# First mixture stage of a hybrid transformer block: who computes the statistics and the normalisation of the next stage's first rows, and when the other row statistics are taken

**Profiler page.** One profiled execution on the slowest core, in us unless ns is written; L12 is line 12 of the kernel. 1 busy time (PEld: TensorE's weight loads), 2 busy tenths in 40 slices (PEclk: granted clock), 3 DMA queues, 4 the chain that ended last, 5 costly groups with the idle time before them and its releaser, 6 DMA issues. The chain is left out here.

```text
span 2196.0 us, 42556 instructions
## 1 busy us (share of the span) xinstructions
PE 2038.9 (93%) x14462; PEld 1551.1 (71%) x14463; DVE 1493.9 (68%) x2757; ACT 1193.5 (54%) x2382; POOL 1435.9 (65%) x952
## 2 busy tenths in 40 slices
PE   7998999999999988898998889888789999999998
PEld 5776546999999635555665556555554489999994
DVE  6777585333333569999999999999976833333335
ACT  5665322222222259999998998889833232222222
POOL 6775003776767229999999999998940057677660
PEclk9999999999999999999899999999889999999999
DMA  7000100000000422332332232332233000000014
GB/s 298 1 0 1 39 1 14 25 24 24 25 24 25 114 66 98 98 98 88 100 106 98 89 100 94 98 94 94 87 142 134 2 22 24 24 25 25 24 23 119
DMA packets 72343, 141.93 MB, mean 65 GB/s; under 512 B 9979, under 2 KB 43773, under 8 KB 70054
## 3 DMA queue, kind: packets, MB, share of 16 engines
q1 hardware_dynamic: 63142, 121.87, 17.1%
q0 software_dynamic: 9088, 18.63, 3.0%
HBM read 123.82 MB, written 16.65 MB: 64 GB/s over the span
## 5 line engine op out<-in xcount | busy, mean ns | idle before, releaser
L2189 POOL TENSOR_TENSOR m_seen<-m_state,experts 128x1024 f32<-128x1024 f32 x256 | 599.9, 2367 | 58.5 <-DVE m_state L2243 52.6
L2243 DVE TENSOR_TENSOR_SCAN m_state<-experts,ps 128x512 f32<-128x512 f32 x448 | 540.7, 1236 | 1.4 <-PE ps L1748 1.2
L1765 PE MATMUL ps<-ident,m_seen 128*128 128x128 f32 x2048 | 282.7, 283 | 33.4 <-POOL m_seen L2189 33.4
L1765 PEld LDWEIGHTS ps<-ident,m_seen 128*128 128x128 f32 x2048 | 246.7, 146 | 72.0 <-POOL m_seen L2189 50.5
L1970 ACT ACTIVATE experts<-delta,experts 128x512 f32<-128x512 f32 x448 | 291.4, 713 | 1.0 <-DVE delta L2269 0.5
L1479 POOL COPY f_weights<-experts 128x1898 f32 x142 | 252.4, 1778 | 26.9 <-issue 26.5
L1309 PE MATMUL ps<-zu,f_weights 128*128 128x128 f32 x1988 | 242.8, 276 | 3.0 <-issue 1.2
L1309 PE MATMUL first_up_ps<-f_xT,f_weights 128*128 128x128 f32 x1988 | 242.8, 276 | 2.8 <-issue 1.1
L1309 PEld LDWEIGHTS ps<-zu,f_weights 128*128 128x128 f32 x1988 | 233.1, 192 | 6.7 <-issue 5.9
L1309 PEld LDWEIGHTS first_up_ps<-f_xT,f_weights 128*128 128x128 f32 x1988 | 233.1, 192 | 6.6 <-issue 5.7
L2223 DVE TENSOR_TENSOR ps<-m_delta_u,ps 128x512 f32<-128x512 f32 x286 | 193.6, 677 | 13.6 <-PE ps L1723 13.2
(11 more groups left out here) (400 smaller groups left out, 3918.7 us busy)
## 6 DMA issues: line engine op xcount, KB each, us to landing
experts<-m_rows SPq DMA_DIRECT2D x144, 512.0 KB, 3.7
experts<-in_experts SPq DMA_DIRECT2D x17, 1461.0 KB, 18.7
tokens<-f_rows SPq DMA_DIRECT2D x8, 512.0 KB, 5.0
f_rows<-expert_out SPq DMA_DIRECT2D x8, 512.0 KB, 7.0
f_cols<-expert_out SPq DMA_DIRECT2D x8, 512.0 KB, 7.2
out<-X SPq DMA_DIRECT2D x4, 512.0 KB, 3.2
X<-in_x SPq DMA_DIRECT2D x4, 448.0 KB, 6.3
f_xin<-tokens,f_take POOLq DMA_INDIRECT x71
```

Of the source, the lines that this page charges most:

```text
L1765: mm = pe.matmul(Y[:, i // 2, at:at + P], seen[:, n % SEEN, h, i * P:(i + 1) * P], ident[:], is_transpose=True, start=(n == 0 and at == 0) ...
L2189: pool.tensor_tensor(seen[:, n % SEEN], state[:, n % RING], c_rep[:, Q % C_RING, n % C_GROUP, :].unsqueeze(1).to_broadcast([P, HALF, SEG]) ...
L2243: dve.tensor_tensor_scan(state[:, n % RING, h, :], decay_, drive_, before_, ALU.mult, ALU.add).then_inc(s_state, 1)
```

**Timings so far.**

| what | before |
|---|---|
| time, median of 3 runs | 2198.83 us (2195.12 to 2200.92) |
| time of the profiled execution | 2197.76 us |
| its span | 2196.0 us |
| PE busy | 2038.9 us (93%) |
| DVE busy | 1493.9 us (68%) |
| ACT busy | 1193.5 us (54%) |
| POOL busy | 1435.9 us (65%) |
| mean granted TensorE clock | 0.978 |

**Task.**

```python
    x = x + _L0_attn_a_ref(_layernorm(x, axis=-1), ...)      # windowed attention
    x = x + _L0_ffn_ref(_layernorm(x, axis=-1), ...)         # mixture of experts, first stage
    x = x + _L0_attn_b_ref(_layernorm(x, axis=-1), ...)      # two state-space layers with a scan
    x = x + _L0_ffn_ref(_layernorm(x, axis=-1), ...)         # mixture of experts, second stage

def _layernorm(x, axis=-1, eps=1e-05):
    m = jnp.mean(x, axis=axis, keepdims=True)
    v = jnp.var(x, axis=axis, keepdims=True)
    return (x - m) / jnp.sqrt(v + eps)

def _L0_ffn_ref(hidden_states, gate_weight, shared_gate_up, shared_down, experts_gate_up, experts_down):
    out = _swiglu(x, shared_gate_up, shared_down)            # the shared expert, for every token
    ...                                                      # two of eight experts per token, weighted by cw
    for e in range(E):
        y = _swiglu(x, experts_gate_up[e], experts_down[e])
        out = out + cw[..., e:e + 1] * y
    return out
```

**Patch.** Three things in the first mixture stage's late groups. The variances of the first 4 tiles (512 rows) and their inverse square roots are computed by GpSimd in a chain of small operations (the function existed inside the state-space stage and is now shared), instead of by VectorE with a square root on ScalarE; the inverse root is a power and one step of refinement. The 4 tiles are normalised by ScalarE (Identity with scale and bias) behind chunk 0 of the last late group, instead of by VectorE in the first one's fourth piece. And VectorE takes `row_sums` of the first 4 tiles where it did, beside piece 1, but those of the other 24 tiles after the last chunk of the last group, instead of beside each piece. The row sums of the last 4 tiles stay at the very end.

```diff
+        def group_statistics(pool, numbers, s_step, s_shift, rows):
+            done = [0]
+            def own(ins):
+                done[0] += 1
+                ins.then_inc(s_step, 1)
+                pool.wait_ge(s_step, done[0])
+            pool.wait_ge(row_summed, rows)
+            at = lambda k: row_stats[:, 0:GROUP, k]
+            minus_half, share, eps, three_halves, low, gap, var, power, rstd_, shift_ = (numbers[:, k, :] for k in range(SHIFT + 1))
+            pool.memset(minus_half, -0.5)
+            pool.memset(share, 1.0 / D)
+            pool.memset(eps, EPS)
+            own(pool.memset(three_halves, 1.5))
+            own(pool.tensor_tensor(low, at(1), at(4), ALU.add))
+            own(pool.tensor_tensor(low, low, minus_half, ALU.mult))
+            own(pool.tensor_tensor(gap, at(1), at(4), ALU.subtract))
...
+            own(pool.tensor_tensor(power, var, minus_half, ALU.pow))
...
+            own(pool.tensor_tensor(rstd_, power, gap, ALU.mult))
+            pool.tensor_tensor(shift_, low, rstd_, ALU.mult).then_inc(s_shift, 1)
...
+                            unsummed = []
                             def combine(first, stop):
...
                                 dve.wait_ge(s_sum, first // COMBINED + 1)
-                                for j in final:
-                                    row_sums(dve, j)
+                                unsummed.extend(final)
+                                if first // COMBINED == 1:
+                                    for j in unsummed[0:GROUP]:
+                                        row_sums(dve, j)
+                                    del unsummed[0:GROUP]
 
                             def beside_late(g, c):
                                 k = (g - LATE_GROUPS[0]) * NC + c - COMBINE_AFTER
                                 if 0 <= k * COMBINED < len(SHARES):
                                     combine(k * COMBINED, (k + 1) * COMBINED)
-                                if n == 0 and k == 2:
-                                    variances(dve, s_first_stats, s_first_var, FIRST_TILES, 1, summed[0] + GROUP)
-                                if n == 0 and k == 3:
-                                    inverses(dve, s_first_std, s_first_rstd, 1, FIRST_TILES)
-                                    dve.wait_ge(s_pre, FIRST_WEIGHTS)
-                                    for t in range(GROUP):
-                                        ins = layernorm(dve, xn[:, t * P:(t + 1) * P], t)
-                                    ins.then_inc(s_first_ln, 1)
+                                if (g, c) == (LATE_GROUPS[-1], NC - 1):
+                                    for j in unsummed:
+                                        row_sums(dve, j)
                             shared(chunk, end, LATE_GROUPS, beside_late)
...
                             def beside_late(g, c):                       # ScalarE
-                                if n == 0 and (g, c) == (LATE_GROUPS[0], NC - 1):
-                                    deviations(act, s_first_var, s_first_std, 1, FIRST_TILES)
+                                if n == 0 and (g, c) == (LATE_GROUPS[1], 0):
+                                    act.wait_ge(s_first_shift, 1)
+                                    act.wait_ge(s_sum, FIRST_SUMMED)
+                                    for t in range(GROUP):
+                                        ins = act.activation(xn[:, t * P:(t + 1) * P], X[:, t * D:(t + 1) * D], ACT.Identity, scale=first_numbers[:, RSTD, t:t + 1], bias=first_numbers[:, SHIFT, t:t + 1])
+                                    ins.then_inc(s_first_ln, 1)
...
                                 pool.memset(scan_xT[:, :, 0:PAD], 0.0).then_inc(s_pads, 1)
+                                group_statistics(pool, first_numbers, s_first_stats, s_first_shift, summed[0] + GROUP)
                                 pool.wait_ge(s_taps, 16)
```

More of the change, by code:

```diff
@@ L51 @@
 COMBINE_AFTER = 4
+FIRST_SUMMED = 2
 MARK = 64
@@ L195, in deviations @@
             act.activation(of(rstd[:]), of(rstd[:]), ACT.Sqrt).then_inc(s_std, 1)
+        RSTD, SHIFT = 8, 9
+        def group_statistics(pool, numbers, s_step, s_shift, rows):
[14 more added lines that the diff above has]
+            own(pool.tensor_tensor(gap, at(1), at(4), ALU.subtract))
+            own(pool.tensor_tensor(gap, gap, minus_half, ALU.mult))
+            own(pool.tensor_tensor(gap, gap, gap, ALU.mult))
+            own(pool.tensor_tensor(var, at(2), at(5), ALU.add))
+            own(pool.tensor_tensor(var, var, share, ALU.mult))
+            own(pool.tensor_tensor(var, var, eps, ALU.add))
+            own(pool.tensor_tensor(var, var, gap, ALU.add))
+            own(pool.tensor_tensor(power, var, minus_half, ALU.pow))
+            own(pool.tensor_tensor(gap, power, power, ALU.mult))
+            own(pool.tensor_tensor(gap, gap, var, ALU.mult))
+            own(pool.tensor_tensor(gap, gap, minus_half, ALU.mult))
+            own(pool.tensor_tensor(gap, gap, three_halves, ALU.add))
+            own(pool.tensor_tensor(rstd_, power, gap, ALU.mult))
+            pool.tensor_tensor(shift_, low, rstd_, ALU.mult).then_inc(s_shift, 1)
         def layernorm(dve, dst, t):
@@ L871, in ffn @@
                     if n == 0:
-                        s_pre, s_pads, s_first_stats, s_first_var, s_first_std, s_first_rstd, s_first_ln, s_first_turn = (
-                            ts(x) for x in ("pre", "pads", "first_stats", "first_var", "first_std", "first_rstd", "first_ln", "first_turn"))
+                        s_pre, s_pads, s_first_stats, s_first_shift, s_first_ln, s_first_turn = (
+                            ts(x) for x in ("pre", "pads", "first_stats", "first_shift", "first_ln", "first_turn"))
+                        first_numbers = tb("first_numbers", [P, SHIFT + 1, GROUP])
                         s_first_cols, s_taps, s_first_conv = ts("first_cols"), ts("taps"), ts("first_conv")
@@ L1627, in mamba @@
                 nth_kept = {x: k for k, x in enumerate(kept)}
-                RSTD, SHIFT = 8, 9
                 GROUP_STATS, GROUP_LN, GROUP_TURN, GROUP_COLS, GROUP_UP = 4, 9, 10, 11, 14
@@ L2144, in drive @@
                             pool.tensor_tensor(dA[:, n % DECAYS], delta_u[:, U % 2], b_rep[:, AWAY.index(n), :].unsqueeze(1).to_broadcast([P, HALF, SEG]), ALU.mult).then_inc(s_away, 1)
[L2146 to L2176, removed]
                         add_input(0)
@@ L2203, in _ @@
                             if U == N_UNITS - 1 and n == GROUP_STATS:
-                                group_statistics()
+                                group_statistics(pool, numbers, s_group, s_group_shift, summed[0] + TILES)
                     @block.vector
```

**Outcome.** The kernel needs nearly the same time, 0.23% less.

The changed kernel takes 2192.00 us (median of 15 runs) where the kernel before, run beside it, takes 2196.61 us (15 runs). The medians are 4.6 us apart. The ratio is 0.9977 with a 95% interval of 0.9970 to 0.9983, which is 5.1 us shorter, with 3.7 to 6.6 us in the interval. The prediction on record was 2194.4 us (2190.6 to 2198.2).

The account below looks back on a forecast made before the run. VectorE's queue was taken to set the pace of TensorE's late groups. At most 5.4 us could be won, less about 1 us for semaphores and mutual delay: 4.4 us saved, giving 2194.4 us, range 2190.6 to 2198.2.

Parts of the forecast that it names:

- The main cause: Late groups: VectorE's queue sets TensorE's pace; TensorE is idle 4.5 us for products that the down matmuls need.
- The ceiling: Last late group's first up to first convolution, 25.98 us: TensorE needs 20.6 us, so at most 5.4 us can be won.
- the stall just ahead of the last group: Ahead of the last group's first up at 759.00 us: it stays, since the first four tiles' row sums do.
- A count that was wrong: Last late group's stretch: VectorE loses 20 row sums of about 0.22 us there and four just before it.
- The allowance: About 1 us taken off the saving for semaphores and for VectorE and GpSimd in each other's way.
- ScalarE in front of the next silu: Last late group: ScalarE normalises until 764.7 us, about 1 us after the silu could begin; the product still meets TensorE.
- The fear of a slower end: GpSimd's chain doubles to 11 us, ScalarE blocks the silu until 770 us, late row sums spill: 2202 us; slower 0.05.
- The table loads: Last late group's stretch: two table loads of 1.28 us leave ScalarE.
- The row sums put off: Behind the last chunk: 24 row sums need 5.2 us and fit VectorE's 6.28 us wait for the last transposes.
- What follows moves up unchanged: After the last late group's stretch: everything later starts earlier and is otherwise unchanged.

**Why the prediction was right, and which of its terms were off.**

**The main cause, shown.** VectorE is freed ahead of the products that TensorE's down matmuls wait for. It had set the pace: from the last late group's first up matmuls to the first convolution it was busy 25.51 of 25.98 us. That stretch took 25.98 us before and 21.03 us after, 4.95 us less, and in it no wait of a down matmul for a product is left. Most of it is the putting off of 24 row sums: with that alone the stretch was 22.50 us (3.48 us less), with the moved statistics and normalisation alone 23.90 us (2.08 us less). The whole kernel became 4.6 us shorter between medians and 5.1 us by the ratio (0.9977, interval 0.9970 to 0.9983); the prediction took off 4.4 us. It counted from a median of 3 executions, 2198.83 us; the median of 15 is 2196.61 us, and most of the distance between 2194.4 us predicted and 2192.00 us measured is that difference.

**The ceiling.** The prediction counted TensorE's 46 wide passes (128x512) at about 0.43 us from start to start and two sets of transposes and took 20.6 us as the least, so at most 5.4 us to win. The stretch reached 21.03 us, within 0.4 us of it. Counted the same way, TensorE's passes began late by 5.3 us in sum before, every time at a down matmul or the pass right behind one; the waits that the profile names are only 3.4 us of it, so the gain is read from the length of the stretch and not from their sum. The prediction also said that the stall just ahead of the last group would stay, as the first four tiles' row sums did: 1.08 us before, 1.08 us after.

**A count that was wrong and did no harm.** The prediction put 20 of the row sums that VectorE loses into the stretch and four just ahead of it. All 24 stood in it, the first four at 759.59 us, and took 5.24 us there. The sum went by TensorE's passes, so it did not change.

**The allowance was mis-sized.** About 1 us was taken off for semaphores and for VectorE and GpSimd in each other's way, which made 4.4 us of 5.4. The stretch lost 0.4 us against the ceiling, not 1 us. Of mutual delay little is to be seen: six of VectorE's combining steps took 1.68 us beside GpSimd's chain and 1.66 us without it, and three operations of GpSimd's chain took 0.28 to 0.33 us instead of 0.20 us. The chain ran from 756.65 to 762.52 us, 5.87 us where 5.5 us were counted and where the same chain took 5.55 us in the state-space stage. The Trainium skill (SBUF — State Buffer, "Who interferes with whom") states that a VectorE instruction with two operands in on-chip memory contends with a GpSimd instruction that reads that memory, and that the later one blocks. The rows agree only in part. The three stretched operations begin while such combining steps run, but most of the chain's operations that ran beside them took the usual 0.20 us, and with the row sums back beside the pieces only one was stretched and the chain took 5.60 us. What stretched them is not shown; the cost is a few tenths of a microsecond.

**ScalarE in front of the next silu.** The prediction let GpSimd's chain end 4.1 us and ScalarE's normalisation 5.7 us behind the last group's first up (763.1 and 764.7 us of the trace before), about 1 us after the next silu could begin, and held that the product would still meet TensorE in time. Its own terms, 757.4 + 5.5 us, give 762.9 us and not 763.1 us. Measured were 4.3 us and 6.0 us (762.52 and 764.20 us, with the first up at 758.20 us). The next silu began at 764.11 us, its product ended at 765.46 us, and TensorE went from the up matmuls to the down matmuls at 765.89 us without idle time. The step was right, but with hardly any room: the weight load for these matmuls had waited 0.29 us for the product. The fear of a slower end, a chain of 11 us, did not come about.

**The table loads.** The prediction named two table loads of 1.28 us that leave ScalarE, without a price of their own. They had none: with a square root and both loads put back into the changed kernel, the stretch was 21.03 us again. Before the change the square root waited until 761.25 us for VectorE's variances, and the second load held the next silu up to 762.76 us:

```profile
761.25 0.21 ACT L195 ACTIVATE rstd<-rstd 128x4 f32<-128x4 f32 x1 [2.37 <-DVE rstd L185]
761.47 1.28 ACT L1162 ACT_TABLE_LOAD   x1
...
762.76 0.60 ACT L1162 ACTIVATE first_gated<-first_up_ps 128x512 f32<-128x512 f32 x1
```

That silu had ended at 763.36 us, and VectorE took its product only at 765.03 us, behind combining steps and the four normalisations. So even there it was VectorE's queue and not the loads that set the product, as far as the trace shows; no run took the loads alone out. The Trainium skill (ScalarE activation tables: per-element evaluation and per-set limits, "What a function is on this engine") states that two functions in different sets are one load of 1283 ns apart; the rows show the same 1.28 us. What a load costs the kernel depends on where it stands.

**The row sums put off.** The prediction gave them 5.2 us inside a wait of 6.28 us. They took 4.74 us and left 1.51 us of it. With another 24 behind them, 4.74 us more of VectorE, the next stage began 2.39 us later, so the hiding place is real and has an end: 1.51 us of VectorE's wait are left, and 0.81 us by which ScalarE ends after VectorE.

**What follows moves up unchanged.** Right for the next step: from the first convolution to the state-space stage 9.74 us before, 9.73 us after. Single executions differ elsewhere by as much as the change is worth: the late groups began between 735.7 and 739.9 us in the six profiled kernels, whose code is the same up to there. From there to the last group's first up they took 20.4 us in three of them and 20.9 to 21.0 us in the other three, the changed kernel among these; in these three VectorE had waited 1.65 to 1.72 us for a transfer ahead of one piece, in the others 1.11 to 1.17 us. And the changed kernel's profiled execution took 840.5 us from the state-space stage's start to the second mixture stage's shared expert, against 838.4 us before and 836.3 us with the table loads put back. What causes that scatter is not shown. So the effect of a few microseconds is read from the stretch that the change touches, or from medians of many runs. With the statistics and the normalisation moved alone the whole kernel measured 0.9998 (0.9985 to 1.0011) of the time before, and only the stretch, in one profiled execution, tells that this is worth 2.1 us.

**What to carry to other kernels.**

Where TensorE waits for products of an engine that also carries side work, see first whether that engine is busy for nearly the whole stretch (here 25.51 of 25.98 us), and count what stands in its queue ahead of each product; side work without a near reader goes where that engine waits anyway, and its size is held against that wait and against who ends last there. TensorE's passes times their cadence (the time from one start to the next) give the ceiling of such a change from the trace before, and it was reached here to 0.4 us. Before moving work off for the sake of a table load, look whether the load stands in idle time: here the two were free where they waited for nobody.

**What the runs showed of the hardware.**

One row sum of a 128x128 tile lasts 0.28 us in the trace, yet four in a row took 0.87 us and 24 took 4.74 us: one starts about 0.2 us after the other, before that one has ended. A chain of 16 GpSimd operations on four numbers a partition, each waiting for the one before, took 5.87 us with its four fills, one power (1.05 us) among them. Most of the others last 0.20 us and start 0.28 us apart. The variances alone took VectorE about 0.8 us before (square root and inverse apart). So the move made the work itself longer. It cost the kernel nothing that the trace shows: GpSimd ran nothing else there, ScalarE's wait of 0.79 us for the chain's end stayed hidden, and TensorE first loaded the normalised rows at 766.33 us, 3.8 us after that end.
